# Rotary rotation of keys and queries: one operation over both halves instead of one per half

## What was changed

A second table of scales, `sc_turned`, is a copy of `sc_qk` with the second half multiplied by -1. The sine table takes it in place of `sc_qk`. The rotation is then a single addition over both halves, whose second operand is read with the two halves of each head in reverse order. The semaphores that counted two operations per rotation count one.

```diff
-        sc_qk = sp_("sc_qk", [P, 2, HD])
+        sc_qk, sc_turned = sp_("sc_qk", [P, 2, HD]), sp_("sc_turned", [P, 2, HD])
...
-                    halves(sc_qk[:, kind:kind + 1, :]).to_broadcast(shape))
+                    halves((sc_qk, sc_turned)[e][:, kind:kind + 1, :]).to_broadcast(shape))
...
-            pool.wait_ge(qk_scales, 2)
+            pool.wait_ge(qk_scales, 4)
...
-            nc.gpsimd.tensor_tensor(o[:, :, 0, :], a[:, :, 0, :], b[:, :, 1, :], ALU.subtract).then_inc(qr_pool, 1)
-            nc.gpsimd.tensor_tensor(o[:, :, 1, :], a[:, :, 1, :], b[:, :, 0, :], ALU.add).then_inc(qr_pool, 1)
+            nc.gpsimd.tensor_tensor(o, a, b[:, :, ::-1, :], ALU.add).then_inc(qr_pool, 1)
...
             nc.vector.tensor_scalar(sc_qk[:, 1, :], cst[:, C_KS:C_KS + HD], 1.0, None, ALU.add).then_inc(qk_scales, 1)
+            dve.wait_ge(qk_scales, 2)
+            nc.vector.tensor_copy(sc_turned[:, :, 0:HALF], sc_qk[:, :, 0:HALF]).then_inc(qk_scales, 1)
+            nc.vector.tensor_scalar(sc_turned[:, :, HALF:HD], sc_qk[:, :, HALF:HD], -1.0, None, ALU.mult).then_inc(qk_scales, 1)
...
                 a, b, o = [v.rearrange("p (h e d) -> p h e d", h=heads, e=2) for v in (a, b, dst)]
-                nc.vector.tensor_tensor(o[:, :, 0, :], a[:, :, 0, :], b[:, :, 1, :], ALU.subtract).then_inc(done, 1)
-                nc.vector.tensor_tensor(o[:, :, 1, :], a[:, :, 1, :], b[:, :, 0, :], ALU.add).then_inc(done, 1)
+                nc.vector.tensor_tensor(o, a, b[:, :, ::-1, :], ALU.add).then_inc(done, 1)
...
-                pe.wait_ge((qr_ready, qr_pool)[t], 2)
+                pe.wait_ge((qr_ready, qr_pool)[t], 1)
```

More of the change, by code:

```diff
@@ L370, in key_sines @@
                 if t >= 2:
-                    pool.wait_ge(kr_ready, 2 * (t - 1))
+                    pool.wait_ge(kr_ready, t - 1)
                 nc.gpsimd.tensor_tensor(km2[t % 2][:].rearrange("p (g d) -> p g d", g=G), kvrow[:, t, 0:NKV].rearrange("p (g d) -> p g d", g=G),
@@ L818, in key_cosines @@
                 if t >= 2:
-                    dve.wait_ge(kr_ready, 2 * (t - 1))
+                    dve.wait_ge(kr_ready, t - 1)
                 dve.wait_ge(cos_ready, 1)
@@ L840, in scale_keys @@
                 heads = lambda v: v.rearrange("p (g d) -> p g d", g=G)
-                dve.wait_ge(kr_ready, 2 * t + 2)
+                dve.wait_ge(kr_ready, t + 1)
                 dve.wait_ge(k_rstd, t + 1)
```

## What the kernel has to compute

```python
def _rope(x, pos):
    half = HD // 2                                   # HD = 64, half = 32
    inv = 1.0 / THETA ** (jnp.arange(half) / half)
    ang = pos[:, :, None] * inv
    cos, sin = jnp.cos(ang)[:, None], jnp.sin(ang)[:, None]
    x1, x2 = x[..., :half], x[..., half:]
    return jnp.concatenate([x1 * cos - x2 * sin, x2 * cos + x1 * sin], axis=-1)
...
q = _rope(_rms(q, q_norm_scale), pos)                # 8 heads of 64
k = _rope(_rms(k, k_norm_scale), pos)                # 4 heads of 64
scores = jnp.einsum('bghtd,bgsd->bghts', qg, k_all) * SCALE
...
```

## Baseline

| | us |
|---|---|
| time, median of 3 runs (lowest to highest) | 126.36 (126.17 to 128.07) |
| the profiled execution's own time | 127.02 |
| its span on the slowest core, core 7 | 125.2 |
| spans of all cores | 123.1 to 125.2 |
| PE busy | 117.6 (94%) |
| DVE busy | 104.2 (83%) |
| POOL busy | 61.8 (49%) |
| first scores on PE (line 1117) begin | 35.22 |
| first step of the feed-forward part on PE begins | 62.66 |
| rotation of key tile 1 on DVE (lines 797, 798) | 0.28 and 0.28, begun at 30.69 and 30.89 |

### Its profile

The page is one execution under the profiler, slowest core; times in us unless marked ns, Lnnn a source line. Parts: engine busy times, 40 slices in busy tenths (PEclk is TensorE's granted clock), DMA queues, the critical chain, the costliest instruction groups (busy, mean ns, idle before and its releaser), DMA issues.

```text
span 125.2 us, 2243 instructions; the slowest of 8 cores (123.1 to 125.2 us)
## 1 busy us (share of the span) xinstructions
PE 117.6 (94%) x752; PEld 100.1 (80%) x752; DVE 104.2 (83%) x237; ACT 68.0 (54%) x199; POOL 61.8 (49%) x67
## 2 busy tenths in 40 slices
PE   6976899997999999999999999999999999999990
PEld 6972356885688888887988999999999999988870
DVE  1799169899989766999999779999999999999032
ACT  4010069999677889997954656444444244442000
POOL 3303780589999319992484351333333946531000
PEclk9999999999999999999999999999999999999999
DMA  3979996469989600798940000545454500000004
GB/s 72 120 112 390 378 215 171 147 130 308 299 279 356 258 5 0 254 292 275 349 181 3 0 0 5 161 165 171 169 160 169 161 22 0 0 0 5 0 0 168
DMA packets 5915, 18.63 MB, mean 149 GB/s; under 512 B 688, under 2 KB 1328, under 8 KB 5520
## 3 DMA queue, kind: packets, MB, share of 16 engines
q1 hardware_dynamic: 5136, 16.69, 43.3%
q0 software_dynamic: 480, 1.57, 4.8%
q10 hardware_dynamic: 288, 0.22, 0.7%
HBM read 17.96 MB, written 0.52 MB: 148 GB/s over the span
## 4 chain that ended last, share of the span: by engine, by line
PE 69%; DMA 8%; DVE 7%; POOL 5%; issue 4%; ACT 2%; SPq 1%; DVEq 0%; POOLq 0%
PE bank L1002 47%; DMA wq_raw<-wq 8%; PE bank L1147 4%; PE bank L1029 4%; PE bank L1129 3%; PE bank L1019 3%; PE bank L1117 3%; POOL rstd L365 2%; DVE sm L906 2%; PE bank L1213 2%; POOL km L372 1%; POOL rope_S L399 1%; DVE xgTL L746 1%; PE bank L1070 1%; DVE pt L913 1%
## 5 line engine op out<-in xcount | busy, mean ns | idle before, releaser
L441 POOL TENSOR_TENSOR low<-full,high 128x512 fp32r<-128x512 f32 x16 | 21.0, 1314 | 30.0 <-ACT high L583 30.0
L583 ACT ACTIVATE high<-full 128x512 fp32r<-128x512 f32 x32 | 19.7, 632 | 22.4 <-DVE full L935 22.4
L940 DVE TENSOR_TENSOR low<-full,high 128x512 fp32r<-128x512 f32 x16 | 23.9, 1494 | 0.0
L1002 PE MATMUL bank<-x1H,high 128*128 128x256 f32 x64 | 18.4, 287 | 0.0
L1002 PE MATMUL bank<-x1H,low 128*128 128x256 f32 x64 | 18.0, 281 | 0.0
L1002 PE MATMUL bank<-x1L,high 128*128 128x256 f32 x64 | 17.9, 280 | 0.0
L935 DVE SCALAR_TENSOR_TENSOR full<-int,s_up 128x512 f32<-128x512 int32 x16 | 16.5, 1028 | 0.0
L1002 PEld LDWEIGHTS bank<-x1H,high 128*128 128x128 f32 x64 | 12.1, 188 | 1.0 <-POOL low L441 0.5
L1002 PE MATMUL bank<-high,x2H 128*128 128x512 f32 x32 | 12.6, 395 | 0.0
L1002 PE MATMUL bank<-high,x2L 128*128 128x512 f32 x32 | 12.6, 394 | 0.0
L935 DVE SCALAR_TENSOR_TENSOR full<-int,s_dn 128x512 f32<-128x512 int32 x16 | 12.6, 787 | 0.0
(11 more groups left out here) (175 smaller groups left out, 281.3 us busy)
## 6 DMA issues: line engine op xcount, KB each, us to landing
int<-w_steps SPq DMA_DIRECT2D x16, 512.0 KB, 8.8
wkv_raw<-wkv SPq DMA_DIRECT2D x2, 512.0 KB, 10.4
upB_raw<-up_b SPq DMA_DIRECT2D x1, 1024.0 KB, 8.6
s_up<-s_up_in SPq DMA_DIRECT2D x1, 1024.0 KB, 12.0
wo_raw<-wo SPq DMA_DIRECT2D x1, 1024.0 KB, 6.4
xT_raw<-xT SPq DMA_DIRECT2D x2, 256.0 KB, 7.4
wq_raw<-wq SPq DMA_DIRECT2D x2, 256.0 KB, 9.5
wq_raw<-wq SPq DMA_DIRECT2D x1, 512.0 KB, 11.1
```

Of the source, the lines that this page charges most:

```text
L441: nc.gpsimd.tensor_tensor(low_w, full_w, high_w.bitcast(F32), ALU.subtract).then_inc(low_up, 1)
L583: nc.scalar.activation(half_of(slots[j % SLOTS][HIGH], half), half_of(slots[j % SLOTS][FULL], half), ACT.Copy).then_inc(high, 1)
L940: nc.vector.tensor_tensor(low_w, full_w, high_w.bitcast(F32), ALU.subtract).then_inc(low_dn, 1)
L1002: mm = nc.tensor.matmul(dst, w, m, start=(first and i == 0), stop=(last and i == len(pairs) - 1))
```

## On the chip

The kernel now needs 0.66% more time.

With the change the kernel takes 127.24 us, the kernel before 126.44 us beside it (medians of 20 runs each): a ratio of 1.0066, 95% interval 1.0042 to 1.0089. It got slower by 0.8 us.

What follows compares the result with a forecast made beforehand. PE limits the whole span (94% busy), but the change acts at 27 to 35 us, where waits alternate between POOL and DVE. Most of about 0.4 us arrives: 126.36 - 0.35 = 126.0 us, range 125.4 to 126.7.

Steps and rivals of the forecast that it cites:

- The two added table operations cost nothing: Near 18.3 us: two small DVE operations, 0.18 us for one that size, expected to fit before 0.47 us of DVE idling.
- VectorE stands 0.7 to 0.8 us earlier at the scaling of key tile 2: Before 33.16 us: 0.5 to 0.6 us saved at query tile 0's rotation, some 0.1 us at each key tile's.
- The scaling begins no sooner than GpSimd's factor allows, about 0.4 us earlier: Scaling of key tile 2, at 33.16 us: it also needs POOL's norm factor, ending at 32.65, whose queue is not shortened.
- So only about 0.4 us reach the first scores: After key tile 2's scaling: of DVE's 0.7 to 0.8 us, only about 0.4 reach the first scores on PE.
- Most of the gain arrives at the end: From first scores to kernel end: PE has filler work and its own products; most of the 0.4 us arrives, 0.35 counted.
- The strongest way to the other side: Query tile 0's rotation: if DVE and POOL hinder each other, POOL's multiplication and factors come 0.5 us later, time 126.9 us.

## Looking back

### Why the prediction was wrong

The prediction was 126.0 us from 126.36, with a range of 125.4 to 126.7; the measured times are 127.24 after and 126.44 before. The main cause: with one operation per rotation VectorE comes to the scaling of key tile 2 before GpSimd's norm factor is there, GpSimd goes from that factor straight into making the attention mask (0.99 us), and the scaling, begun 0.13 us later, stands until the mask is done, 1.14 us instead of 0.41. What waits for that scaling starts late: the first scores on TensorE by 0.59 us, the last addition, VectorE's last instruction, by 0.75. When GpSimd's mask was made to wait for the scaling, and nothing else was changed, the scaling took 0.42 us and the end came 0.59 us earlier; when GpSimd's rotation of query tile 1 waited as well, it came 0.94 us earlier.

Times on one clock below are counted from the end of GpSimd's first norm factors, as medians of the cores.

- *The two added table operations cost nothing: held.* With the table kept and two additions per rotation again, the kernel took 0.9992 (0.9923 to 1.0061) of the time before, and its last addition ended when it did before, at 97.59 us. On six of the eight cores VectorE still idles for 0.41 to 0.99 us behind the two operations.
- *VectorE stands 0.7 to 0.8 us earlier at the scaling of key tile 2: held in the number, only in part for the reason given.* It began its last operation ahead of the scaling at 31.83; such an operation starts the next one 0.34 us later, so VectorE was free near 32.17. On the one clock that is 7.12 us, against 7.83 before: 0.71 earlier. Some 0.54 us of it, though, are not the saved instruction. In the kernel before, GpSimd's product came between the two halves of query tile 0's rotation (28.81 to 29.54), and the second half stood, 0.95 us against 0.41 for the first (0.95 again with the two additions put back). The single operation, begun at 28.21, left no place between, and the product, begun at 28.48, stood in its turn, 1.00 us in place of 0.73. The prediction's sum took the 0.95 us for the cost of two halves.
- *The scaling begins no sooner than GpSimd's factor allows, about 0.4 us earlier: held.* It began 0.35 us earlier (7.48 against 7.83). Between the factor's end (32.65) and the scaling's start (33.16) the kernel before had 0.51 us, and the prediction did not say where 0.1 of it would go: the scaling began 0.11 us after the factor's end (7.37), and the factor came 0.05 later than before (7.32).
- *"So only about 0.4 us reach the first scores": this step failed.* It took the scaling's length, 0.41 us, for a property of the operation. It was short because VectorE was then behind schedule and held SBUF with one operation after another, while GpSimd's mask stood, 1.83 us for a work of 0.99. That cost the kernel before little: only VectorE's small negation of the query factors, two operations further on, ended with the mask, 0.38 us long, where 0.16 was measured out of the mask's way. Being early turned this round. The 0.35 us gained became 0.38 lost at the end of the scaling, and the negation, now 0.65 us behind GpSimd's next product, made it 0.59 at the first scores; with the negation moved ahead of the scaling they came 0.21 us earlier.
- *Most of the gain arrives at the end: there was a loss to arrive, and it did, whole.* 0.59 us at the first scores, 0.59 where TensorE transposes key tile 3, 0.75 at the last addition; where the last 0.16 us came in is not shown. A second collision stood ready at key tile 3: GpSimd, no longer held up at its mask, now rotates query tile 1 just as VectorE rotates key tile 3 (1.17 us instead of two times 0.29). By itself it cost next to nothing: with GpSimd's rotation alone made to wait, the last addition still ended at 98.28 us, against 98.34. But it took back gains elsewhere. With the mask alone made to wait, the scaling of key tile 3 met GpSimd's rotation and took 1.42 us; with the negation moved ahead, the rotation of key tile 3 took 1.43 us, and the end came 0.09 us later than in the changed kernel.
- *The strongest way to the other side was that the earlier and longer operation on VectorE delays GpSimd's multiplication and the factors behind it by 0.5 us, 126.9 us in all.* The kind was right, the place and the direction were not. GpSimd's multiplication of a key tile did grow, from 0.73 to 1.00 us, but its last factor came only 0.05 us later (7.37 against 7.32). The cost lay in VectorE standing behind GpSimd. The 0.95 us of the second half in the kernel before had shown that very direction.

The Trainium skill, page SBUF — State Buffer, section "Who interferes with whom", says that a VectorE instruction with two inputs in SBUF contends with a GpSimd instruction that reads SBUF. The same page of the Trainium skill, section "SBUF: two separate sides", says that the one held up blocks fully rather than sharing the bandwidth. The trace agrees in both: 1.14 us for the scaling, which ends 0.28 us after the mask, while the subtraction behind it, with one input in PSUM, takes 0.68 us as in the kernel before, although GpSimd was in its next product. Two inputs are not the only case here: the negation has a single one, in SBUF, and stood as well, 0.65 us in place of 0.16.

### What to carry to other kernels

When a change brings one engine earlier to a wait, ask what the engine that it waits for does next, and whether the two can run together; a GpSimd operation off the critical path that has been harmless for being held up can become the thing that holds up. A duration read from a trace belongs to its neighbours in time: 0.41 and 1.14 us here are the same instruction. The remedy was order, not less work: two waits on GpSimd turned a loss of 0.75 us at the last addition into a gain of 0.19 in the trace, a gain too small for the mean spans to confirm (123.78 ± 0.20 us against 123.85 ± 0.09).

### What the runs showed of the hardware that was not expected

Who goes first is not settled by who began first, as the records give the starts. In the kernel before, the mask began at 32.62 us, and VectorE operations begun later, at 32.83 and 33.16, ran their 0.43 and 0.41 us ahead of it. With one useless VectorE addition in front of the scaling, the mask stood for 0.26 us and then went ahead of the scaling. The same section "Who interferes with whom" of the Trainium skill's page SBUF — State Buffer has the order of issue decide; it is so in the changed kernel (mask at 32.41, scaling at 32.54), not in the kernel before. What decides was not found.

The collision was there to be read before the change, in the feed-forward part. These are rows of the kernel before, two of VectorE and one of GpSimd:

```profile
75.86 0.68 DVE L940 TENSOR_TENSOR low<-full,high 128x512 fp32r<-128x512 f32 x1
...
78.00 1.73 DVE L940 TENSOR_TENSOR low<-full,high 128x512 fp32r<-128x512 f32 x1
...
77.89 1.29 POOL L441 TENSOR_TENSOR low<-full,high 128x512 fp32r<-128x512 f32 x1 [2.83 <-ACT high L583]
```

The same VectorE operation takes 0.68 us alone and 1.73 us when it begins 0.11 us after GpSimd's.

Not every GpSimd operation excludes VectorE for its whole length. In the kernel before, the power operation that makes a norm factor (128x4) ran from 31.64 for 1.01 us, and within it VectorE scaled key tile 1 in the usual 0.41 us, the kind of instruction that took 1.14 us behind the mask:

```profile
32.09 0.41 DVE L843 TENSOR_TENSOR kvrow<-krot,rstd 128x256 f32<-128x256 f32 x1
```
